# Wider narrow exponentials, earlier norms, other ends of the first attention and earlier last scatters in a two-layer transformer kernel

**Profiler page.** How to read it: one execution, slowest core, us unless ns; L and a number is a source line. 1 busy time by engine, 2 the same in 40 slices (tenths; PEclk the granted TensorE clock), 3 DMA queues, 4 the chain that set the end, 5 groups by cost and what they waited for, 6 DMA issues and landing times. The chain is left out here.

```text
span 1738.2 us, 30810 instructions
## 1 busy us (share of the span) xinstructions
PE 1603.0 (92%) x10249; PEld 1104.6 (64%) x10250; DVE 951.1 (55%) x1846; ACT 946.1 (54%) x1521; POOL 447.5 (26%) x495
## 2 busy tenths in 40 slices
PE   6979999999999969999699999999579977997998
PEld 5833333333333338888578888888468966896887
DVE  6726656666545556887433333333366555655885
ACT  5679999999999944444222222222243434433432
POOL 0101121122121113556212222222333013001665
PEclk9989999999999989999899999999789988998999
DMA  7882856846723148224621111111402020000001
GB/s 239 224 227 87 197 151 140 211 137 141 164 38 67 24 154 308 95 70 152 233 68 51 51 49 53 49 48 52 139 26 73 1 73 1 1 1 4 25 24 49
DMA packets 88019, 169.40 MB, mean 97 GB/s; under 512 B 13504, under 2 KB 47808, under 8 KB 84768
## 3 DMA queue, kind: packets, MB, share of 16 engines
q1 hardware_dynamic: 80728, 146.90, 30.1%
q0 software_dynamic: 7056, 20.95, 3.7%
q10 hardware_dynamic: 128, 0.13, 0.1%
HBM read 96.67 MB, written 71.26 MB: 97 GB/s over the span
## 5 line engine op out<-in xcount | busy, mean ns | idle before, releaser
L836 ACT ACTIVATE probs<-ps_s 128x1024 f32<-128x1024 f32 (+3 forms) x640 | 511.9, 942 | 12.6 <-PE ps_s L902 9.9
L919 PE MATMUL ps_o<-probs,V 128*17 128x512 f32 (+3 forms) x2560 | 293.3, 536 | 2.3 <-POOL probs L824 1.7
L824 POOL TENSOR_SCALAR_AFFINE_SELECT probs<-probs 128x512 f32<-128x512 f32 x128 | 97.6, 770 | 428.2 <-ACT probs L836 426.9
L1645 DVE COPY slot_hT<-ps_hT 128x512 f32<-128x512 f32 x71 | 49.1, 691 | 196.4 <-PE ps_hT L1687 196.4
L902 PEld LDWEIGHTS ps_s<-Q_even,K_even 50*128 50x128 f32 x640 | 55.5, 187 | 133.3 <-ACT probs L836 119.6
L1695 PE MATMUL ps_slot_y<-we_out,slot_hT 128*128 x568 | 136.3, 383 | 2.2 <-issue 1.4
L2183 POOL TENSOR_TENSOR h_lo<-h,h_hi 128x512 fp32r<-128x512 f32 x64 | 89.5, 1417 | 178.4 <-DVE h L2229 178.4
L902 PEld LDWEIGHTS ps_s<-Q_odd,K_odd 50*128 50x128 f32 x640 | 54.7, 183 | 123.6 <-ACT probs L836 117.8
L902 PE MATMUL ps_s<-Q_even,K_even 50*128 50x512 f32 (+3 forms) x640 | 123.9, 445 | 9.1 <-DMA Q_even<-shift_parts 8.0
L902 PE MATMUL ps_s<-Q_odd,K_odd 50*128 50x512 f32 (+3 forms) x640 | 122.6, 438 | 0.6
L1606 POOL DMA_INDIRECT routed_rows<-slot_y,home_row x71 | 69.3, 977 | 175.1 <-ACT slot_y L1625 169.7
(11 more groups left out here) (274 smaller groups left out, 3933.1 us busy)
## 6 DMA issues: line engine op xcount, KB each, us to landing
weight_parts<-weight_hi SPq DMA_DIRECT2D x20, 512.0 KB, 4.4
weight_parts<-weight_lo SPq DMA_DIRECT2D x20, 512.0 KB, 5.1
we_hi<-weight_parts SPq DMA_DIRECT2D x19, 512.0 KB, 4.9
we_lo<-weight_parts SPq DMA_DIRECT2D x19, 512.0 KB, 7.3
slot_rows<-slots_in SPq DMA_DIRECT2D x71, 128.5 KB
qk_parts<-qk_hi SPq DMA_DIRECT2D x32, 256.0 KB, 4.8
qk_parts<-qk_lo SPq DMA_DIRECT2D x32, 256.0 KB, 5.7
we_hi<-attended_parts SPq DMA_DIRECT2D x16, 512.0 KB, 6.7
```

Of the source, the lines that this page charges most:

```text
L824: pool.affine_select(out=block_of, in_=block_of, compare_op=ALU.is_ge, fill=0.0, base=0, pattern=[[0, HG], [1, P]], channel_multiplier=-1) ...
L836: act.activation(probs[:, at % PROB_BUFS, 2 * p:2 * p + 2, off:BT], ps_s[:, s % SCORE_BUFS, :, off:BT], ACT.Exp).then_inc(exp_ok, 1)
L919: last = pe.matmul(ps_o[32 * h:32 * h + DH + 1, s % 2, off:BT], k["V"][:, group, SEQ_TILES * b + t, h, :], probs[:, at % PROB_BUFS, h, off ...
L1645: dve.tensor_copy(hT[:, :, :], ps_h[:, :, :]).then_inc(hT_ok, 1)
```

**Old kernel.**

| | before |
|---|---|
| median of 3 runs | 1742.82 us |
| profiled execution, its own time | 1740.07 us |
| its span | 1738.2 us |
| TensorE busy | 1603.0 us, 92% |
| ScalarE busy | 946.1 us, 54% |
| VectorE busy | 951.1 us, 55% |
| GpSimd busy | 447.5 us, 26% |
| DMA | 169.40 MB |

**Task.**

```python
x = x + _L0_attn_ref(_layernorm(x), wq, wk, wv, wo)        # 16 heads of 16, causal, 2 x 2048 tokens of 256
x = x + _L0_ffn_ref(_layernorm(x), router, ...)            # shared expert, and the top 2 of 8 experts
x = x + _L1_attn_ref(_layernorm(x), W)                     # one head of 256, causal: x + softmax(x K^T) V
x = x + _L1_ffn_ref(_layernorm(x), W1, b1, W2, b2)         # ternary weights, ReLU, 1024 hidden
```

**Change tried.** First attention: the calls of 256 and 128 columns for each head are made for all four heads at once, from scores that two pairs write side by side to one buffer; the look-ahead of TensorE is counted in these calls.

```diff
     SCORE_BUFS, PROB_BUFS = 3, 4
-    LEAD = {0: 4, P: 6, 2 * P: 6, 3 * P: 4}
+    LEAD = {0: 4, P: 4, 2 * P: 5, 3 * P: 4}
+
+    SCORES, END = [], []
+    for at, (_, g) in enumerate(STEPS):
+        SCORES += [(at, p) for p in (((0, 1),) if TILE_LIST[g][2] >= 2 * P else ((0,), (1,)))]
+        END.append(len(SCORES))
     SPREAD_AFTER = [5 if q == 0 else 3 for q in TURN]
+    LAST_BLOCK = SLICES * UNITS - 1
```

```diff
+            def score_block(s, parts, off):
+
+                if len(parts) == 1:
+                    return ps_s[s % SCORE_BUFS][:, :, off:BT]
+                return ps_s[s % SCORE_BUFS][:, :, 0:2 * (BT - off)].rearrange("p h (m c) -> p m h c", m=2)
+
...
-                for at, (u, g) in enumerate(STEPS):
+                for s, (at, parts) in enumerate(SCORES):
+                    u, g = STEPS[at]
                     off = TILE_LIST[g][2]
-                    if at >= PROB_BUFS:
+                    if at >= PROB_BUFS and parts[0] == 0:
                         act.wait_ge(pv_ok, at - PROB_BUFS + 1)
-                    for p in range(2):
-                        s = 2 * at + p
-                        act.wait_ge(scores_ok, s + 1)
-                        act.activation(probs[:, at % PROB_BUFS, 2 * p:2 * p + 2, off:BT],
-                                       ps_s[:, s % SCORE_BUFS, :, off:BT], ACT.Exp).then_inc(exp_ok, 1)
+                    out = probs[:, at % PROB_BUFS, 2 * parts[0]:2 * parts[-1] + 2, off:BT]
+                    if len(parts) == 2:
+                        out = out.rearrange("p (m h) c -> p m h c", m=2)
+                    act.wait_ge(scores_ok, s + 1)
+                    act.activation(out, score_block(s, parts, off), ACT.Exp).then_inc(exp_ok, 1)
```

```diff
-                pool.wait_ge(k["first_in"], 16 * (STACK_LOADS + 2))
+                pool.wait_ge(zero_out, 16)
+                load_shift_rows(pool, io, 0, 0, k["first_stacks"][0], k["first_in"])
+                pool.wait_ge(k["first_in"], 16 * (STACK_LOADS + 2 + 2))
...
+                def last_result():
+
+                    n, s = LAST_BLOCK, SLICES - 1
+                    dve.wait_ge(sums_ok, 3 * n + 1)
+                    dve.tensor_tensor(sums_lo[:, :], ps_o[:, s % 2], sums_hi[:, :].bitcast(F32), ALU.subtract
+                                      ).then_inc(sums_ok, 1)
+                    dve.wait_ge(picked_ok, n + 1)
+                    dve.tensor_copy(by_query[:, :, :].rearrange("p t h -> p (t h)"), ps_s[0][:, 0, 0:TB * HG]).then_inc(norm_ok, 1)
+                    dve.wait_ge(norm_ok, 4 * n + 1)
+                    dve.reciprocal(by_query[:, :, :], by_query[:, :, :]).then_inc(norm_ok, 1)
+                    dve.wait_ge(norm_ok, 4 * n + 2)
+                    dve.tensor_copy(wide[:, :, :, :], by_query[:, :, :].unsqueeze(3).to_broadcast([P, TB, HG, 32])
+                                    ).then_inc(norm_ok, 1)
+                    dve.wait_ge(picked_ok, n + 2)
+                    dve.wait_ge(sums_ok, 3 * n + 3)
+                    dve.tensor_tensor(result[:, :], sums[:, s % 2], ps_s[2][:, 0], ALU.mult).then_inc(norm_ok, 1)
+                    dve.wait_ge(norm_ok, 4 * n + 4)
+                    dve.wait_ge(stored[s % 2], 16 * ROWS_OUT * (n // 2))
+                    dve.tensor_copy(out_hi[:, s % 2], result[:, :]).then_inc(norm_ok, 1)
+                    dve.wait_ge(norm_ok, 4 * n + 5)
+                    dve.tensor_tensor(out_lo[:, s % 2], result[:, :], out_hi[:, s % 2].bitcast(F32), ALU.subtract
+                                      ).then_inc(result_ok, 1)
...
+                def project_rows(t):
+
+                    (hi, lo), (w_hi, w_lo) = ((front_rows(k, 0, n) for n in range(2)),
+                                              (projection(k, n).rearrange("p (c n) -> p c n", n=D) for n in range(2)))
+                    out = k["ps_second"][:, :, :].rearrange("p n (t d) -> p (n t) d", d=D)
+                    for d in range(DC):
+                        o = t * P
+                        mm3(pe, out[:, t], (hi[:, d, o:o + P], lo[:, d, o:o + P]), (w_hi[:, d], w_lo[:, d]), d == 0, d == DC - 1)
+
+                def last_denominators():
+
+                    pe.wait_ge(sums_ok, 3 * LAST_BLOCK + 2)
+                    for t in range(TB):
+                        at, out = slice(t * P, (t + 1) * P), ps_s[0][:, 0, HG * t:HG * t + HG]
+                        pe.matmul(out, sums_hi[:, at], pick[:, :, 0], start=True, stop=False)
+                        last = pe.matmul(out, sums_lo[:, at], pick[:, :, 0], start=False, stop=True)
+                    last.then_inc(picked_ok, 1)
+
+                def spread_inverse():
+
+                    pe.wait_ge(norm_ok, 4 * LAST_BLOCK + 3)
+                    for t in range(TB):
+                        last = pe.transpose(ps_s[2][:, 0, t * P:(t + 1) * P], wide[:, t].rearrange("p h r -> p (h r)"),
+                                            k["ident"][:, :])
+                    last.then_inc(picked_ok, 1)
+
...
+                pe.wait_ge(exp_ok, len(SCORES))
+                pe.wait_ge(k["front_in"], 16 * FRONT_LOADS)
+                for t in (0, 1):
+                    project_rows(t)
+                last_denominators()
+                project_rows(2)
+                spread_inverse()
+                project_rows(3)
 
...
                 def project(i, j, n):
+                    if is_first(i):
+                        pe.sem_inc(y_ok, 2)
+                        return
```

```diff
-    POOL_RESTS = 2
+    POOL_RESTS = 1
...
-                sp.wait_ge(table_step, TABLE_STEPS)
-                sp.wait_ge(s_ok, 2 * BLOCKS)
-                sp.wait_ge(scattered, 16 * TOP_K * TILES)
                 sp.wait_ge(spare_ok, 16)
                 sp.wait_ge(pads_out, 16 * EXPERTS)
+                sp.wait_ge(scattered, 16 * TOP_K * TILES)
+                sp.wait_ge(table_step, TABLE_STEPS)
+                for i in range(2):
+                    load_slot_rows(sp, k, i, i)
...
+                    scale_rows(i, j)
                     gated(i, 1)
-                    scale_rows(i, j)
-                    for f in POOL_RESTS, POOL_RESTS + 1:
-                        gated(i, f)
+                    for f in range(POOL_RESTS, FC):
+                        if f + 1 < FC:
+                            gated(i, f + 1)
                         gated_rest(i, f)
```

```diff
+MEASURE_AT, ROOT_AT, APPLY_AT = 9, SEQ_TILES - 3, SEQ_TILES - 2
...
+        following_norm = k["next_norm"] = layer_norm(k, "ln4" if b else "ln3_next", k["next_space"][b])
+        AHEAD, next_row = (1, 0) if b else (SEQ_BLOCKS, SEQ_TILES)
...
+                def next_applied():
+
+                    w = following_norm
+                    dve.wait_ge(w["std_ok"], 1)
+                    dve.reciprocal(w["rstd"][:, 0:AHEAD], w["std"][:, 0:AHEAD]).then_inc(w["rstd_ok"], 1)
+                    dve.wait_ge(w["rstd_ok"], 1)
+                    norm_scale(dve, w, 0, lambda t: k["next_xn"][:, t:t + 1, :], next_row)
...
+                    if 0 <= q - MEASURE_AT < AHEAD:
+                        if not b:
+                            dve.wait_ge(summed, TOP_K * (q - MEASURE_AT + 1))
+                        norm_measure(dve, following_norm, q - MEASURE_AT, q - MEASURE_AT, next_row)
+                    if q == APPLY_AT:
+                        next_applied()
...
+                    if q == ROOT_AT:
+                        w = following_norm
+                        act.wait_ge(w["moments_ok"], TB * AHEAD)
+                        act.activation(w["std"][:, 0:AHEAD], w["moments"][:, 0:AHEAD, :, 1], ACT.Sqrt, bias=k["eps"][:, 0:1]
+                                       ).then_inc(w["std_ok"], 1)
...
+                    if b:
+                        if i:
+                            dve.wait_ge(norm["rstd_ok"], 1)
+                            norm_scale(dve, norm, i, lambda t: xn[:, i, t:t + 1, :], T0 + TB * i)
+                        return
...
-                norm_root(act, norm, 0, 0)
...
-                norm_measure(dve, norm, 0, 0)
-                norm_apply(dve, norm, 0, 0, lambda t: xn[:, 0, t:t + 1, :])
-
```

More of the change, by code:

```diff
@@ L3 @@
+import itertools
 from contextlib import ExitStack
@@ L206, in _, with norm_space, layer_norm @@
             dve.tensor_copy(k["head_sel"][:, :], k["head_sum"][:, :]).then_inc(picked, 1)
[L209 to L215, removed]
+def norm_space(k, mem, stem, blocks):
+    return {name: mem.enter_context(k["nc"].sbuf_tensor(f"{stem}_{name}", [P, blocks, TB] + shape, F32))
+            for name, shape in (("stats", [6]), ("moments", [2]), ("std", []), ("rstd", []))}
+def layer_norm(k, stem, space):
+    norm = {"X": k["X"], "eps": k["eps"], "k": k, **space}
     for name in ("stats_ok", "moments_ok", "std_ok", "rstd_ok", "xn_ok"):
@@ L218, in layer_norm, with norm_parts @@
     return norm
+def norm_parts(norm):
+    return [norm[name] for name in ("stats_ok", "moments_ok", "std_ok", "rstd_ok", "xn_ok")]
 def norm_measure(dve, w, b, j, first=0):
@@ L240, in norm_apply, with norm_scale @@
```

(47 more changed lines are left out.)

69 lines of the change are left out of this document (39 added, 30 removed).

**Estimate beforehand.** ScalarE's exponentials were taken to set the first attention's pace, TensorE nearly as full. Savings of 10 + 6 + 4.5 + 4 + 6, about 30 us, from 1743 gave 1713 us, between 1702 and 1728 us.

**Effect.** Faster: a run takes 2.3% less time than it did.

The changed kernel takes 1701.99 us, the median of 4 runs between 1697.49 and 1703.01 us, where the kernel before takes 1742.24 us in the same rounds (with the earlier three runs). The ratio is 0.9772, with a 95% interval of 0.9754 to 0.979: a gain of 40 us. The profiled execution took 1701.12 us.

A forecast was written before the change was run, and what follows sets the result against it.

The forecast's parts named there:

- The merges: First attention: one exponential call in place of two, for 512 and 256 elements in 32 query blocks, saves about 10 us.
- The rival, a look-ahead too short for three buffers: First attention: merged scores fill buffers, ScalarE waits 1 us in each of 32 blocks, 1765 us; chance of slower 0.03.
- The start: First attention's start: loading the shift rows ahead hides most of an 8.0 us DMA wait, say 6 us.
- The end: First attention's end: tiny reciprocal replaces 3.35 us one, 3 us net; next phase's norm some 1.5 us sooner; together 4.5 us.
- Doing block 0's projection early: First attention's end: projection runs in TensorE's idle time; the next phase's norm starts some 1.5 us sooner.
- The hand-over: Hand-over to the experts: TensorE waits 9.5 us for slot rows; earlier scatters and loads return about 4 us.
- The forecast's second reason, loads ahead of the phase boundary: Hand-over to the experts: loads issued before the phase boundary, with earlier scatters, return about 4 us together.
- The norms: Second layer: of 12.5 us waits on normalised rows (7.7 and 4.8), 6 us net is saved.
- The loss feared inside the attentions: Second layer's attentions: the square root adds ScalarE table switches where TensorE has little slack; no separate size, within 6 us net.

**Why the prediction was right in direction and too small in size.**

The forecast was 1713 us, 30 us less than before; 1702 us, 40 us less, was measured, at the very edge of the range of 1702 to 1728 us. The main cause of the 40 us is two parts of about equal weight: the merged exponentials of the first attention (10.6 us for both merges) and the norms moved into the second layer's attentions (about 10 us between the two kernels, 13.7 us when put back alone). The new end of the first attention gives about 7 us and the earlier last scatters about 2.5 us.

- **The merges, forecast at 10 us.** The size held, 10.6 us with the merges taken back alone, but the reasoning did not, so that part of the agreement is luck. The forecast priced each call by busy time divided by calls and gave the wide pair (256 columns for each head) 7.6 us and the narrow pair (128 columns) 2.4 us. Calls that follow one another without a wait start 0.90 us apart for 1024 elements, 0.48 us for 512 and 0.28 us for 256, so in such a row merging saves 0.06 us for the wide pair and 0.08 us for the narrow one, 4.5 us in 32 blocks. The other 6 us are waits that went. The busy quotients held hidden waits: in 32 blocks the first call behind the 512-element pair started about 0.35 us late, because TensorE had its scores behind 1.05 us of value matmuls. With the wide pair merged TensorE puts those scores in front: 13.4 us less in the times from call to call there, with 2.6 us given back at the narrow pair. Merging only the narrow pair left the attention at 520.6 us, against 520.0 us split, and giving the split calls one more score pair ahead made it 529.3 us. So the order alone, without the buffer that the wide merge frees, doesn't help; the wide merge alone, and the free buffer with the old order, were not run.
- **What the Trainium skill says of it.** The Trainium skill, "ScalarE: Activation LUTs", section "What ACT_TABLE_LOAD costs", gives an ACTIVATE 186 ns and 0.833 ns for each element, with back-to-back ones overlapping by about 93 ns; by that, 64 calls fewer save about 6 us, as an estimate. The traces agree on the elements (0.90 us for 1024, 0.69 us for 768) but leave only 50 to 67 ns for a call in an unbroken row. The Trainium skill, "PSUM — Partial Sum Buffer", section "Engine vs sequencer instructions", has matmuls start and complete in program order; the traces agree, as with the calls split the late scores, written at 189.36 us, stand behind the value matmuls that the program has in front of them.
- **The rival, a look-ahead too short for three buffers.** The forecast gave it as the way to a slower kernel: merged scores fill a buffer each, ScalarE waits 1 us in each of 32 blocks, 1765 us. Running short of buffers is real, but it strikes the split calls, as the 529.3 us show. What may be a trace of it in the merged kernel are the 2.6 us at the narrow pair; its cause was not isolated.
- **The start, forecast at 6 of 8.0 us.** This step was sized too high. The wait row named the DMA of the shift rows for the whole 8.0 us, but they begin at TensorE's last matmul before a phase boundary: in the kernel before, the other engines start at about 100.0 us, and the memset of the sums ends at 101.2 us. Only what lies behind it was the DMA's: the first score matmul came at 103.9 us, and comes at 101.9 us now. The first exponential comes 2.1 us sooner, and in the six other kernels with this part 0.2 to 1.6 us. No run took this part back alone.
- **The end, forecast at 4.5 us.** The tail gave 3.4 us, where 3 us were counted. Doing block 0's projection early was forecast at 1.5 us and gives more: with the old end put back the token phase is 3.8 us longer than the mean of the others, 3.3 us of it before the first block's slot numbers. There the projection's matmuls opened the phase, and for their first 5.8 us, after 8.3 us in which TensorE was idle, the granted clock was 0.50.
- **The hand-over, forecast at 4 us.** Between the two kernels it is 3.8 us, with the part taken back alone 2.6 us. The gain is in the scatters: counted from the last slot numbers the last one ends 2.4 us sooner. The forecast's second reason, loads ahead of the phase boundary, gives nothing that shows, as the loads still wait for the last scatter. The wait for slot rows that the forecast read hardly changed: 7.2 of its 9.5 us stand at the hand-over, and 6.6 us are left.
- **The norms, forecast at 6 us.** This is the step whose miss made the total too small. It counted TensorE's waits for normalised rows, 7.7 us in the second key phase and 4.8 us at the MLP's start, and took half away for barriers and table switches. The 7.7 us came from a stretch that ends before the phase does: over the whole key phase there were three such waits, 10.6 us. The key phase became 9.9 us shorter: TensorE is idle 7.8 us less, since VectorE has 11 us less to do there, and its matmuls take 2.1 us less as the granted clock rises from 0.87 to 0.92. The MLP starts 4.8 us sooner. The loss feared inside the attentions is not clear of the spread: they are 0.7 and 1.1 us longer, but with the norms taken out again the first is longer still (113.1 us, against 112.3 us with them and 111.6 us before), and the second is 117.1 to 118.7 us in six kernels with them and 117.5 and 117.7 us in the two without. The loss that came instead was not foreseen. In the MLP's first block the square root's table load, 1.28 us, once hidden in the start, now stands before the first hidden rows:

```profile
1553.14 1.28 ACT L242 ACT_TABLE_LOAD   x1 [3.38 <-DVE next_mlp_moments L236]
1554.43 0.30 ACT L242 ACTIVATE next_mlp_std<-next_mlp_moments,eps 128x4 f32<-128x4 f32 x1
1554.64 1.82 ACT L2336 ACTIVATE h_hi<-ps_h,b_columns 128x512 fp32r<-128x512 f32 x3
```

  TensorE's first matmul there begins at 1550.64 us, and ScalarE's first hidden rows follow 4.0 us later, against 2.3 us before (1592.54 to 1594.86 us). That block is 2.6 us longer; with the norms put back it is 29.4 us again. In the five other kernels with the norms early it is 29.9 to 32.1 us with the load in the same place, so the loss lies between 0.4 and 2.6 us.
- **What no run settles.** 1.9 us of the attention, 2.0 us of the token phase (187.9 us before, 185.9 us with only the end put back), 1.2 us of the hand-over and 1.6 us in the experts have no experiment; those of the token phase and the experts are no larger than the spread of such stretches between profiles.

**What to carry to other kernels.**

When an engine that sets the pace runs short calls, look at the distance from start to start, not at busy time: a distance above that of an unbroken row is a hidden wait for the engine that feeds it, even where the idle column shows nearly nothing. Merging calls can be worth more than the calls' own cost where it frees a buffer, so that the feeding engine can do its next piece before a long one. Test merges one by one: here the narrow one alone left the attention at 520.6 us, against 520.0 us without it. A wait that spans a phase boundary is only partly due to the releaser that its row names, as the 8.0 us at the first attention's start, of which 2.1 us were won. And sum a wait over the whole phase, not over its start: of the key phase's 10.6 us for normalised rows 4.8 us stood at its start.

**What the runs showed of the hardware that was not expected.**

- Exponentials in an unbroken row start 0.90, 0.69, 0.48 and 0.28 us apart for 1024, 768, 512 and 256 elements, while the durations of single ones are 1.01 to 1.19, 0.80 to 0.97, 0.59 to 0.78 and mostly 0.38 us. With only the narrow pair merged, the late call shows an idle time of only 0.21 us where its start is 0.45 us behind the row (0.93 us after a call of 512).
- The granted clock of the second key phase was 0.85 and 0.87 with TensorE's waits of 10.6 us and 0.92 without them, between its two levels of 1.2 and 2.4 GHz. TensorE's own busy time for the same 253 or 254 matmuls was 42.5 and 39.9 us with the waits and 37.8 us without.
- With the old end put back, the granted clock was 0.50 (1.2 GHz) in the token phase's first 5.8 us, behind 8.3 us in which TensorE was idle, and a matmul of 256 columns took 0.41 us there, 0.28 us after it.
